# Gated attention of eight batches on one core: a state per head for the second half of the sequence, the norm weight on GpSimd

## The chip, the cores and the metric

The kernel runs on one core of one Trainium2 chip. What counts is the device time of one execution in microseconds. The text calls the engines PE (TensorE), DVE (VectorE), ACT (ScalarE), POOL (GpSimd) and SP (SyncE, which here only issues DMAs), as the profile does. Each engine runs its own list of instructions in order, and semaphores tie the lists together.

## What is computed

x and ctx have 8 batches of 512 tokens of 512 numbers, in 4 heads of 128. Queries are the layer-normed x; keys and values are both ctx. Everything is float32.

```
ig, fg = gates from (q, k, v), per token and head
cum    = cumsum(log_sigmoid(fg))
log_D[s, t] = cum[s] - cum[t] + ig[t]        for t <= s
D      = exp(log_D - max_t log_D)
C      = (q k^T / sqrt(128)) * D
Cn     = C / (max(|sum_t C|, exp(-max log_D)) + 1e-6)
h      = Cn v ;  normed per head, times (1 + ln_weight)
x      = x + tanh(g_xattn) * h
x      = x + tanh(g_ffn) * mixture_of_8_experts(layernorm(x), top 2, with a capacity)
```

Because log_D splits into a part of s and a part of t, the kernel computes D as exp(cols[t] - maxima[s]), where cols[t] is ig[t] - cum[t] and maxima[s] is the running maximum of cols up to s.

## The kernel before

The program has three stages. Attention of the eight batches takes the first 310 us or so, routing (ranks, tables, gathers) goes to about 370 us, and the eight experts take the rest. The change touches attention alone.

Attention is a software pipeline over batches. Every engine has a function `slot(b)` that lists its work of one slot in an order written out by hand: the attention of batch b, the front (norm of x, transposes, gates) of b+1 and b+2, the back (norm of heads, residual, second norm, router) of b-1 and b-2. A token tile is 128 tokens, so a batch has four (t = 0 to 3). A head's work in a slot is:

- ACT, `exponentials(b, h)`, L1052: four ACTIVATEs write decay tile t for the queries from t*128 on, 512, 384, 256 and 128 columns. The maxima come over a DMA that broadcasts a row to 128 partitions (`spread_maxima`, L449), after `store_maxima` (L442).
- POOL, `mask(b, h)`, L611: one affine_select zeroes what lies above the diagonal in the four diagonal blocks (512 columns).
- PE, `scores(b, h)`, L782: four products of k and q with the same four widths into PSUM.
- DVE, `weigh(b, h)`, L1413: four operations multiply decay by the scores.
- PE, `outputs(b, h)`, L791: ten pairs (query tile, earlier key tile) of 129 columns each; ACT copies the result in `copy_head`, L1058.

Around it, in the order of the slot, stand on ACT the copies of transposes (`copy_front` L1033 for b+1 and b+2, `copy_back` L1064 for b-2), `normalise_heads(b-1, 0)` before `copy_gates` (L1073) and `normalise_heads(b-1, 1)` before `exponentials(b, 3)`, both L1082. On PE stand `turn_front` (L730), `turn_back` (L810), `gate_products` (L744), `fold_gates` (L751), `router_products` (L818), `gate_sums` (L757, L760) and `turn_gates` (L767). On DVE a slot is: head statistics (L1425), weigh 0, `back_stats`, `front_stats` (L1356), `back_norm`, weigh 1, `front_norm` (L1365), residual half 0, `gates_first` (L1381), head statistics, `gate_logs`, weigh 2, `gate_columns`, `gate_maxima` (L1399), residual half 1, weigh 3, `second_stats` (L1356), `copy_logits`, `gate_tops`, head statistics, `second_norm` (L1365). A residual half is two multiplications of the heads by the norm weight (L1463) and two additions onto x (L1468). `turn_back` of the next slot waits for the xn that `second_norm` writes, and ACT's first `copy_back` waits for it. In the slot of the last batch ACT also runs `lows` (L1140, one-hot rows for routing), `lows(0, 2)` right behind `exponentials(b, 0)`.

On SP, nine small stores of zeros into padding rows (L484 to L491) stand ahead of `slot(-1)`, whose first entry is `load_front(1)` (L423, x of batch 1) and whose last is `store_maxima(0)`; `slot(0)` begins with `spread_maxima(0)`.

Of the kernel before, what the change touches and what calls it, by code (L numbers as in the profile page):

```python
# [27 lines left out]
P = 128  # L28
# [31 lines left out]
CTX_BUFS = 3  # L60
START = 3
# [18 lines left out]
def build(nc, x, ctx_in, g_xattn, g_ffn, w_ig, b_ig, w_fg, b_fg, ln_w, w_router, w1, b1, w2, b2, out):  # L80
# [9 lines left out]
    with stack:  # L90
# [81 lines left out]
        decay = [sb(f"decay{p}", [P, ST, S], F32, a_mem) for p in range(2)]  # L172
# [52 lines left out]
        heads_normed = sem("heads_normed")  # L225
        abs_made = sem("abs_made")
# [14 lines left out]
        scored = sem("scored")  # L241
        head_summed = sem("head_summed")
# [72 lines left out]
        def back_ps(t, spread):  # L315
# [5 lines left out]
        SCORE_ORDER = [0, 1, 3, 2]  # L321
        MADE = [1, 3, 3, 4]
        READ = [-3, -1, -1, 0]
        NEEDED = [1, 2, 4, 4]
        score_ps = [PS[:, SCORE, 0:S], PS[:, SCORE + 1, 0:S - P], PS[:, SCORE + 2, 0:S - 2 * P],
                    PS[:, SCORE + 1, S - P:S]]

# [91 lines left out]
        def _(sp):  # L419
# [63 lines left out]
            load_ctx(1)  # L483
            sp.dma_start(xn_dram[TOK:TOK + P, :], zeros[:, :]).then_inc(xn_stored, 16)  # L484
# [8 lines left out]
            for b in range(-1, B):  # L493
                slot(b)
# [81 lines left out]
        def _(pool):  # L576
# [29 lines left out]
            def mask(b, h):  # L606

                wait_past(pool, decay_made, at(b, 4, h + 1))
                diag = decay[h % 2][:, :, :].rearrange("p t s -> p (t s)")
                diag = bass.AP(diag.tensor, diag.offset, [list(diag.ap[0]), [S + P, ST], [1, P]])  # L610
# [98 lines left out]
        def _(pe):  # L709
# [67 lines left out]
            def scores(b, h):  # L777
                p = b % 2
                for place, t in enumerate(SCORE_ORDER):

                    wait_past(pe, scored, at(b, 16, 4 * h + READ[place]))
                    T.matmul(score_ps[t], kT[p][:, h, t * P:(t + 1) * P], qT[p][:, h, t * P:S],  # L782
                             start=True, stop=True).then_inc(scores_made, 1)

            def outputs(b, h):
                p = b % CTX_BUFS
                wait_past(pe, head_copied, at(b, 4, h))
                for s in range(ST):
                    pe.wait_ge(scored, at(b, 16, 4 * h + NEEDED[s]))
                    for t in range(s + 1):  # L790
                        ins = T.matmul(head_ps[:, s, 0:DH + 1], decay[h % 2][:, t, s * P:(s + 1) * P],  # L791
                                       vs[p][:, t, h, 0:DH + 1], start=(t == 0), stop=(t == s))
# [1049 lines left out]
```

## Time and profile before

| | us |
|---|---|
| median of 3 runs | 1904.91 (1904.54 to 1905.46) |
| the profiled execution, whole | 1903.81 |
| its span | 1902.1 |
| PE busy in the span | 1808.4 |
| DVE busy | 1279.3 |
| ACT busy | 1100.7 |
| POOL busy | 689.4 |

The span begins with the first instruction; 1.7 us of the profiled execution lie outside it. Busy time of PE is modelled, and an engine that is busy 95% of the span is a fact about the experts first: they are four fifths of the time. For the change, the attention slots have to be read by themselves, from one `second_norm` to the next.

### The profile page before, as it was taken

How to read it: one execution, taken by the hardware profiler on the slowest of the kernel's cores; microseconds unless marked ns; L12 is line 12 of the kernel's file. 1: busy time of each engine (PE TensorE's matmuls, PEld its weight loads, DVE VectorE, ACT ScalarE, POOL GpSimd, SP SyncE). 2: the span in 40 equal slices, each digit the busy share in tenths (PEclk: the TensorE clock that was granted, in tenths of full speed). 3: DMA queues.
4: the chain of work that ended last, by engine and by line, in shares of the span. 5: the costliest groups of instructions: out<-in, count | busy, mean ns of one | idle time of the engine just before them, and what ended most of it. 6: DMA issues, size and time to landing. Idle time of an engine off the chain costs nothing.

```text
span 1902.1 us, 29803 instructions
## 1 busy us (share of the span) xinstructions
PE 1808.4 (95%) x11068; PEld 1568.3 (82%) x11068; DVE 1279.3 (67%) x2890; ACT 1100.7 (58%) x2022; POOL 689.4 (36%) x507
## 2 busy tenths in 40 slices
PE   5999986699999999999999999999999999999997
PEld 3777765688888888888888888888888888888886
DVE  3799978786657665766576657665766576667551
ACT  3668667665555555555655565556555655565542
POOL 1101110425343533353435333533353435343333
PEclk8999987699999999999999999999999999999999
DMA  5364624525555555555555555555555555555544
GB/s 187 99 224 175 210 101 126 135 54 112 98 117 100 109 100 115 102 109 101 112 103 110 100 112 102 113 97 113 102 113 98 112 102 112 100 111 93 96 74 58
DMA packets 177777, 214.41 MB, mean 113 GB/s; under 512 B 20464, under 2 KB 102512, under 8 KB 176608
## 3 DMA queue, kind: packets, MB, share of 16 engines
q0 software_dynamic: 50176, 90.77, 31.4%
q1 hardware_dynamic: 127456, 121.74, 20.5%
q8 instruction: 88, 1.44, 0.3%
q14 instruction: 57, 0.47, 0.1%
HBM read 123.10 MB, written 89.34 MB: 112 GB/s over the span
## 4 chain that ended last, share of the span: by engine, by line
PE 85%; DVE 8%; ACT 3%; issue 2%; DMA 1%; SPq 1%; POOL 1%; POOLq 0%; DVEq 0%; ACTq 0%
PE PS L964 41%; PE PS L942 35%; PE PS L791 2%; PE PS L920 2%; PE PS L782 2%; DVE stats L1356 1%; PE PS L810 1%; DVE decay L1413 1%; PE PS L730 1%; DVE x_lo L1701 1%; DVE stats L1425 1%; DVE xn L1365 1%; DVE x_back L1468 1%; PE PS L744 1%; DVE heads L1463 1%
## 5 line engine op out<-in xcount | busy, mean ns | idle before, releaser
L644 POOL DMA_INDIRECT out_dram<-y_out,rows_now x288 | 484.0, 1681 | 813.0 <-ACT y_out L1272 734.8
L942 PE MATMUL PS<-x_hi,w_hi 128*128 128x270 f32 x1792 | 520.0, 290 | 6.2 <-DVE x_lo L1701 4.3
L942 PE MATMUL PS<-x_lo,w_hi 128*128 128x270 f32 x1792 | 516.5, 288 | 0.0
L942 PE MATMUL PS<-x_hi,w_lo 128*128 128x270 f32 x1792 | 516.2, 288 | 0.0
L964 PE MATMUL PS<-w_hi,h_hi 128*120 128x512 f32 x1152 | 458.0, 398 | 6.7 <-DVE h_lo L1708 6.7
L964 PE MATMUL PS<-w_lo,h_hi 128*120 128x512 f32 x1152 | 453.8, 394 | 0.0
L964 PE MATMUL PS<-w_hi,h_lo 128*120 128x512 f32 x1152 | 453.2, 393 | 0.0
L942 PEld LDWEIGHTS PS<-x_hi,w_hi 128*128 128x128 f32 x1792 | 339.3, 189 | 31.2 <-issue 4.6
L942 PEld LDWEIGHTS PS<-x_lo,w_hi 128*128 128x128 f32 x1792 | 340.2, 190 | 21.0
L942 PEld LDWEIGHTS PS<-x_hi,w_lo 128*128 128x128 f32 x1792 | 339.0, 189 | 0.0
L964 PEld LDWEIGHTS PS<-w_hi,h_lo 128*120 128x120 f32 x1152 | 208.9, 181 | 58.8
L964 PEld LDWEIGHTS PS<-w_hi,h_hi 128*120 128x120 f32 x1152 | 209.1, 182 | 41.8 <-DVE h_lo L1708 6.1
L964 PEld LDWEIGHTS PS<-w_lo,h_hi 128*120 128x120 f32 x1152 | 209.1, 182 | 32.0
L1272 ACT ACTIVATE y_out<-PS,weight_now 120x512 f32<-120x512 f32 x216 | 148.7, 688 | 86.7 <-PE PS L964 86.7
L1722 DVE TENSOR_TENSOR c_rows<-PS,c_rows 128x270 f32<-128x270 f32 x256 | 112.3, 439 | 123.6 <-PE PS L942 119.9
L1708 DVE TENSOR_TENSOR h_lo<-h_raw,h_hi 128x540 fp32r<-128x540 f32 x256 | 183.1, 715 | 12.1 <-ACT h_hi L1241 12.1
L1722 DVE TENSOR_TENSOR c_top<-PS,c_first 128x270 f32<-128x270 f32 x256 | 111.9, 437 | 112.9 <-PE PS L942 112.5
L1241 ACT ACTIVATE h_raw<-c_rows,b_now 128x540 f32<-128x540 f32 x128 | 95.3, 745 | 150.8 <-DVE c_rows L1722 150.8
L1722 DVE TENSOR_TENSOR c_top<-PS,c_top 128x270 f32<-128x270 f32 x256 | 110.8, 433 | 97.7 <-PE PS L942 97.7
L1241 ACT ACTIVATE h_raw<-c_top,b_now 128x540 f32<-128x540 f32 x128 | 95.7, 748 | 108.7 <-DVE c_top L1722 108.1
L1229 ACT CAST w_hi<-w_raw 128x512 fp32r<-128x512 f32 (+1 forms) x192 | 129.1, 689 | 36.2 <-DVE w_raw L1660 27.5
L1672 DVE TENSOR_TENSOR w_lo<-w_raw,w_hi 128x512 fp32r<-128x512 f32 (+1 forms) x192 | 147.7, 771 | 0.1
(194 smaller groups left out, 2283.2 us busy)
## 6 DMA issues: line engine op xcount, KB each, us to landing
w_raw<-in_L_ffn_W_dram SPq DMA_DIRECT2D x128, 256.0 KB, 4.0
w_raw<-in_L_ffn_W_dram SPq DMA_DIRECT2D x64, 512.0 KB, 4.5
x_front<-in_x_dram SPq DMA_DIRECT2D x8, 1024.0 KB, 7.0
vs<-in_ctx_dram SPq DMA_DIRECT2D x32, 256.0 KB, 4.9
maxima<-maxima_rows SPq DMA_DIRECT2D x8, 1024.0 KB, 4.6
x_back<-in_x_dram SPq DMA_DIRECT2D x8, 1024.0 KB, 8.8
out_dram<-x_back SPq DMA_DIRECT2D x8, 1024.0 KB, 6.8
xn_rows<-xn SPq DMA_DIRECT2D x8, 1024.0 KB, 7.5
```

What stands on the lines that cost most here:

```text
L644: G.indirect_dma_start(out=out[:, :], out_offset=bass.IndirectOffsetOnAxis(ap=rows_now[0:RT, u % HI:u % HI + 1], axis=0), in_=y_out[0:RT, ...
L782: T.matmul(score_ps[t], kT[p][:, h, t * P:(t + 1) * P], qT[p][:, h, t * P:S], start=True, stop=True).then_inc(scores_made, 1)
L791: ins = T.matmul(head_ps[:, s, 0:DH + 1], decay[h % 2][:, t, s * P:(s + 1) * P], vs[p][:, t, h, 0:DH + 1], start=(t == 0), stop=(t == s))
L920: ins = T.transpose(PS[:, XB + n % 2, k * P:k * P + RT], gathered[0:RT, s, k * P:(k + 1) * P], ident[0:RT, 0:RT])
L942: ins = T.matmul(product_at(k, i), w[:, slot, a, kt * P:(kt + 1) * P], v[:, side, x, kt, :], start=(kt == 0 and n == 0), stop=(kt == 1 and ...
L964: ins = T.matmul(PS[0:RT, YB + u % 2, :], tile_of_h(h, i, t), w[:, pair % 4, j, :], start=(i == 0 and n == 0), stop=(i == 3 and n == 2))
L1229: A.copy(w1_hi[:, p % 4, a:z, :], w1_raw[:, p % 4, a:z, :]).then_inc(w1_upper, 1)
L1241: ins = A.activation(dst[:, 2 * (k % 2) + row, halves, :], src, ACT.Gelu, bias=b1_now[:, 2 * pair_of(k) + row:2 * pair_of(k) + row + 1])
L1272: A.activation(mine, src, ACT.Copy, scale=weight_now[0:RT, u % HI:u % HI + 1]).then_inc(y_ready, 1)
L1672: ins = V.tensor_tensor(w1_lo[:, p % 4, a:z, :], w1_raw[:, p % 4, a:z, :], w1_hi[:, p % 4, a:z, :].bitcast(F32), ALU.subtract)
L1708: V.tensor_tensor(h_lo[:, 2 * (k % 2) + row, halves, :], h_raw[:, 2 * (k % 2) + row, halves, :], h_hi[:, 2 * (k % 2) + row, halves, :].bit ...
L1722: V.tensor_tensor(dst, product_at(k, i), other, ALU.add).then_inc(c_made, 1)
```

## The change

- Queries of the second half (tokens 256 to 511) no longer meet the keys of the first half one by one. For each head a state is made: the sum over the first 256 tokens of k times (v and 1), each token weighted by exp(cols[t] - maxima[255]). A query of the second half takes its faded copy, q times exp(maxima[255] - maxima[s]), times that state.
- So decay has 256 and 128 columns per key tile instead of 512, 384, 256, 128. `exponentials` writes 256, 128, 256, 128; `scores` makes 256, 128, 256, 128 in two PSUM groups; `weigh` is two DVE operations, of 512 and 256 elements; `outputs` has six pairs and two products with the state.
- New: `weight_logs` (DVE, first in the slot, waits for the maxima), `exp_weights` (ACT, 8 elements, behind `exponentials(b, 0)`), `weigh_values` (POOL, two multiplications of 520 elements, behind mask 0), `exp_fade` (ACT, two ACTIVATEs of 256 elements for each pair of heads, in two places), `fade_queries` (POOL, one multiplication of 512 elements for each pair), `states` (PE, four products of 129 columns for each pair), `copy_state` (ACT, 258 elements for each pair).
- The multiplication by the norm weight goes from DVE to POOL (`weigh_heads`, two of 512 elements for each half) for all batches but the last.
- DVE's residual half 0 moves behind `gate_maxima`, half 1 behind weigh 3.
- On SP, `slot(-1)` moves ahead of the nine stores into padding rows.

The core of the diff:

```diff
@@ sync
             load_ctx(1)
+            slot(-1)
             sp.dma_start(xn_dram[TOK:TOK + P, :], zeros[:, :]).then_inc(xn_stored, 16)
...
-            for b in range(-1, B):
+            for b in range(0, B):
                 slot(b)
@@ gpsimd
+            def weigh_values(b):
+                pool.wait_ge(front_copied, at(b, 8, 8))
+                pool.wait_ge(w_made, at(b, 1, 1))
+                wait_past(pool, state_made, at(b, 2, 0))
+                for t in range(2):
+                    each = w_first[:, t, :].rearrange("p (h o) -> p h o", o=1).to_broadcast([P, NH, VW])
+                    ins = G.tensor_tensor(v_first[:, t, :, :], vs[b % CTX_BUFS][:, t, :, :], each, ALU.mult)
+                ins.then_inc(v_weighed, 1)
+            def fade_queries(b, r):
+                pool.wait_ge(fade_made, at(b, 2, r + 1))
+                wait_past(pool, head_summed, at(b, 4, 0))
+                mine = slice(2 * r, 2 * r + 2)
+                G.tensor_tensor(q_faded[:, mine, :], qT[b % 2][:, mine, HALF:S], fade[:, mine, :], ALU.mult).then_inc(q_scaled, 1)
+            def weigh_heads(b, half):
+                pool.wait_ge(heads_normed, at(b, 2, half + 1))
+                hs = heads[b % 2]
+                for t in range(half * ST // 2, (half + 1) * ST // 2):
+                    ins = G.tensor_tensor(hs[:, t, :, 0:DH], hs[:, t, :, 0:DH], gvec[:, :].rearrange("p (h c) -> p h c", h=NH), ALU.mult)
+                ins.then_inc(heads_weighed, 1)
             def slot(b):
-                if there(b):
-                    for h in range(NH):
-                        mask(b, h)
+                mask(b, 0)
+                weigh_values(b)
+                fade_queries(b, 0)
+                mask(b, 1)
+                when(b - 1, weigh_heads, 0)
+                mask(b, 2)
+                fade_queries(b, 1)
+                when(b - 1, weigh_heads, 1)
+                mask(b, 3)
@@ tensor
             def scores(b, h):
-                for place, t in enumerate(SCORE_ORDER):
-                    wait_past(pe, scored, at(b, 16, 4 * h + READ[place]))
-                    T.matmul(score_ps[t], kT[p][:, h, t * P:(t + 1) * P], qT[p][:, h, t * P:S],
-                             start=True, stop=True).then_inc(scores_made, 1)
+                for v in range(2):
+                    wait_past(pe, scored, at(b, 2 * NH, 2 * h + v - 1))
+                    for u in range(2):
+                        t = 2 * u + v
+                        ins = T.matmul(score_ps[v][:, u, :], kT[p][:, h, t * P:(t + 1) * P], qT[p][:, h, t * P:(u + 1) * HALF],
+                                       start=True, stop=True)
+                    ins.then_inc(scores_made, 1)
@@ tensor, slot
                 when(front, turn_front, 6)
+                when(b, states, 0)
                 when(front, turn_front, 7)
...
                 when(b, outputs, 1)
+                when(b, states, 1)
@@ scalar, slot
                 when(b, exponentials, 0)
+                when(b, exp_weights)
                 if b == B - 1:
                     lows(0, 2)
                 when(last, copy_back, 0, False)
                 when(front, copy_front, 3)
+                when(b, exp_fade, 0)
...
                 when(front, copy_front, 6)
+                when(b, copy_state, 0)
...
                 when(b, copy_head, 0)
+                when(b, exp_fade, 1)
                 when(back, normalise_heads, 0)
...
                 when(b, copy_head, 1)
+                when(b, copy_state, 1)
@@ vector
             def weigh(b, h):
                 dve.wait_ge(decay_masked, at(b, 4, h + 1))
-                for place, t in enumerate(SCORE_ORDER):
-                    dve.wait_ge(scores_made, at(b, 16, 4 * h + MADE[place]))
-                    d = decay[h % 2][:, t, t * P:S]
-                    V.scalar_tensor_tensor(d, score_ps[t], SCORE_SCALE, d, ALU.mult, ALU.mult).then_inc(scored, 1)
+                for v, d in enumerate((decay_even(h), decay_odd(h))):
+                    dve.wait_ge(scores_made, at(b, 2 * NH, 2 * h + v + 1))
+                    V.scalar_tensor_tensor(d, score_ps[v], SCORE_SCALE, d, ALU.mult, ALU.mult).then_inc(scored, 1)
@@ vector, slot
+                when(b, weight_logs)
...
-                when(back, residual, 0, chain)
...
                 when(front, gate_maxima)
+                when(back, residual, 0, chain)
+                when(b, weigh, 3)
                 when(back, residual, 1, chain)
-                when(b, weigh, 3)
```

## Rows read from the trace of the kernel before

**Rows 1.** The page: busy time of each engine, share of the span.

```profile
PE 1808.4 (95%) x11068; PEld 1568.3 (82%) x11068; DVE 1279.3 (67%) x2890; ACT 1100.7 (58%) x2022; POOL 689.4 (36%) x507
```

**Rows 2.** Windows by slot: length, busy PE PEld DVE ACT POOL, clock, DMA share, GB/s.

```profile
102.10:136.60 34.50, 31.25 (x216) 24.90 (x215) 31.28 (x102) 24.55 (x60) 3.31 (x4) 0.95 0.55 187
...
168.80:201.00 32.20, 30.17 (x217) 23.38 (x216) 30.58 (x98) 24.22 (x60) 3.31 (x4) 1.00 0.56 196
...
233.20:268.00 34.80, 32.36 (x230) 24.56 (x228) 29.10 (x95) 24.44 (x59) 4.58 (x5) 1.00 0.37 134
268.00:303.00 35.00, 27.81 (x170) 22.86 (x170) 27.31 (x80) 23.92 (x59) 2.56 (x4) 0.85 0.20 70
```

**Rows 3.** Chain of waits in a steady slot: start us, length us, what.

```profile
203.37 0.67 PE PS L810 x4
...
222.79 1.10 issue
...
226.79 1.59 DVE decay L1413 x4
...
235.53 0.04 issue
```

**Rows 4.** Timeline of ACT in that slot: start, length, work, idle before it.

```profile
204.06 0.58 ACT L1064 COPY xnT<-PS 128x512 f32<-128x512 f32 x1 [1.09 <-PE PS L810]
...
218.70 0.58 ACT L1069 COPY logit_rows<-PS 128x512 f32<-128x512 f32 x1 [0.86 <-PE PS L818]
...
222.63 1.90 ACT L1052 ACTIVATE decay<-maxima,cols 128x512 f32<-128x512 f32 x4
```

**Rows 5.** Groups by shape, slot at 168.8 us: busy us, mean ns, idle before.

```profile
L791 PE MATMUL PS<-vs,decay 128*128 128x129 f32 x80 | 9.8, 278 | 0.0
...
L1052 ACT ACTIVATE decay<-maxima,cols 128x512 f32<-128x512 f32 x4 | 2.9, 731 | 0.0
...
L1413 DVE SCALAR_TENSOR_TENSOR decay<-PS,decay 128x512 f32<-128x512 f32 x4 | 2.7, 680 | 0.0
L1463 DVE TENSOR_TENSOR heads<-heads,gvec 128x512 f32<-128x512 f32 x4 | 2.5, 675 | 0.0
...
L1052 ACT ACTIVATE decay<-maxima,cols 128x128 f32<-128x128 f32 x4 | 1.6, 398 | 0.0
...
L1413 DVE SCALAR_TENSOR_TENSOR decay<-PS,decay 128x128 f32<-128x128 f32 x4 | 1.1, 279 | 0.0
```

**Rows 6.** Timelines of POOL and DVE: a mask alone, a mask beside DVE's multiplications.

```profile
45.48 0.63 POOL L611 TENSOR_SCALAR_AFFINE_SELECT decay<-decay 128x512 f32<-128x512 f32 x1 [40.03 <-ACT decay L1052]
...
256.81 2.08 POOL L611 TENSOR_SCALAR_AFFINE_SELECT decay<-decay 128x512 f32<-128x512 f32 x1 [5.90 <-ACT decay L1052]
...
257.73 1.69 DVE L1463 TENSOR_TENSOR heads<-heads,gvec 128x512 f32<-128x512 f32 x2
```

**Rows 7.** Timelines of SP's queue and DVE at the start.

```profile
12.26 1.92 SPq L484 DMA_DIRECT2D xn_rows<-zeros  x1
...
18.52 0.46 SPq L423 DMA_DIRECT2D x_front<-in_x_dram  x1
...
38.79 0.32 SPq L449 DMA_DIRECT2D maxima<-maxima_rows  x1
...
25.26 2.47 DVE L1356 BATCH_NORM_STATS2 stats<-x_front 128x6 f32<-128x512 f32 x4 [6.45 <-DMA x_front<-in_x_dram]
```

**Rows 8.** Timelines of DVE and PE: first weighing and last norm of slot 1.

```profile
73.14 1.68 DVE L1413 SCALAR_TENSOR_TENSOR decay<-PS,decay 128x512 f32<-128x512 f32 x4 [1.92 <-POOL decay L611]
...
105.22 0.66 PE L810 MATMUL PS<-ident,xn 128*128 128x128 f32 x4 [1.51 <-DVE xn L1365]
```

**Rows 9.** Windows of 4 us around that wait, columns as in Rows 2.

```profile
103.00:107.00 4.00, 1.80 (x14) 1.25 (x12) 4.00 (x11) 2.13 (x6) 0.77 (x1) 1.00 1.03 323
107.00:111.00 4.00, 3.97 (x21) 3.97 (x22) 3.79 (x18) 2.73 (x5) 0.00 (x0) 0.57 1.02 341
```

**Rows 10.** Timeline of ACT: the first one-hot rows of the last batch's slot.

```profile
268.79 1.28 ACT L1140 ACTIVATE one_lo<-iota_p,rb 128x128 f32<-128x128 f32 x4 [1.17 <-DVEq L1533]
```

More of the change, by code:

```diff
@@ L60 @@
 CTX_BUFS = 3
+HALF = S // 2
 START = 3
@@ L225, in build @@
         heads_normed = sem("heads_normed")
+        heads_weighed = sem("heads_weighed")
         abs_made = sem("abs_made")
@@ L785, in outputs, with states @@
+            def states(b, r):
+                pe.wait_ge(v_weighed, at(b, 1, 1))
+                wait_past(pe, state_copied, at(b, 2, r))
+                for i in range(2):
+                    h = 2 * r + i
+                    for t in range(2):
+                        ins = T.matmul(state_ps[:, i, :], vs[b % CTX_BUFS][:, t, h, 0:DH], v_first[:, t, h, 0:DH + 1],
+                                       start=(t == 0), stop=(t == 1))
+                ins.then_inc(state_made, 1)
             def outputs(b, h):
-                p = b % CTX_BUFS
+                values = vs[b % CTX_BUFS]
+                mine = decay[h % 2]
@@ L787, in outputs @@
                 wait_past(pe, head_copied, at(b, 4, h))
[L788 to L792, printed above, removed]
+                for s in (0, 2, 1, 3):
+                    u, v = s // 2, s % 2
+                    pe.wait_ge(scored, at(b, 2 * NH, 2 * h + v + 1))
+                    T.matmul(head_ps[:, s, 0:DH + 1], mine[:, u, v * P:(v + 1) * P], values[:, 2 * u, h, 0:DH + 1],
+                             start=True, stop=(s == 0))
+                    if v == 1:
+                        ins = T.matmul(head_ps[:, s, 0:DH + 1], mine[:, u, HALF:HALF + P], values[:, s, h, 0:DH + 1],
+                                       start=False, stop=(u == 0))
+                    if u == 1:
+                        pe.wait_ge(q_scaled, at(b, 2, h // 2 + 1))
+                        pe.wait_ge(state_copied, at(b, 2, h // 2 + 1))
+                        ins = T.matmul(head_ps[:, s, 0:DH + 1], q_faded[:, h, v * P:(v + 1) * P], state[:, h, 0:DH + 1],
+                                       start=False, stop=True)
@@ L1051, in exponentials, with exp_weights, exp_fade, copy_state @@
                 for t in range(ST):
-                    ins = A.activation(decay[h % 2][:, t, t * P:S], maxima[p][:, h, t * P:S], ACT.Exp,
-                                       bias=cols[p][:, t, h:h + 1], scale=-1.0)
+                    u, v = t // 2, t % 2
+                    place = decay_odd(h)[:, u, :] if v else decay_even(h)[:, u, :]
+                    ins = A.activation(place, maxima[p][:, h, t * P:(u + 1) * HALF], ACT.Exp, bias=cols[p][:, t, h:h + 1], scale=-1.0)
                 ins.then_inc(decay_made, 1)
+            def exp_weights(b):
+                act.wait_ge(w_logged, at(b, 1, 1))
+                wait_past(act, v_weighed, at(b, 1, 0))
+                A.activation(w_first[:, :, :], w_log[:, :, :], ACT.Exp).then_inc(w_made, 1)
+            def exp_fade(b, r):
+                wait_past(act, q_scaled, at(b, 2, r - 1))
+                for h in range(2 * r, 2 * r + 2):
+                    ins = A.activation(fade[:, h, :], maxima[b % 2][:, h, HALF:S], ACT.Exp, bias=maxima[b % 2][:, h, HALF - 1:HALF], scale=-1.0)
+                ins.then_inc(fade_made, 1)
+            def copy_state(b, r):
+                act.wait_ge(state_made, at(b, 2, r + 1))
+                wait_past(act, head_summed, at(b, 4, 0))
+                A.activation(state[:, 2 * r:2 * r + 2, 0:DH + 1], state_ps, ACT.Copy, scale=SCORE_SCALE).then_inc(state_copied, 1)
             def copy_head(b, h):
```

50 lines of the change are left out of this document (36 added, 14 removed).

## The prediction

> **What bounds the kernel now.** I read the page first: PE is busy 95% of the span [rows 1], but that is the experts, which the change leaves alone. Then the windows by slot: a steady attention slot lasts 32.2 us, and DVE has 30.58 us of work in it, PE 30.17, ACT 24.22, POOL 3.31 [rows 2]. With lists that run in order, sums like these say who could bound, not who does. So I read the chain of waits. It starts when the xn of an earlier batch is ready at 203.3 us, runs on PE to 222.8, then on DVE (maximum scan, residual half 1, weigh 3 at 226.79, statistics, second norm) to 235.53, the next xn [rows 3]: 32.2 us. The timeline of ACT shows a second path beside the first half of it: from the first `copy_back` at 204.06 to the end of the second half's head norms at 222.63, 18.57 us, of which ACT is idle about 1.1 us (0.86 waiting for the router, and one pause of 0.26) [rows 4]. PE and ACT arrive together. Whoever relieves PE and DVE alone leaves ACT.
>
> **What DVE and PE lose.** A weighing goes from 1280 elements in four operations to 768 in two. DVE takes (680 - 279)/384 = 1.04 ns an element [rows 5]; four take 1.59 us in the chain [rows 3], two by the slope about 0.95: 0.65 saved, 2.6 us a slot. The norm weight takes 4 x 0.63 = 2.5 us off DVE (675 ns each, overlapping by a little, [rows 5]); `weight_logs` adds about 0.15. So DVE falls to some 26 us with its small pauses. On PE a score loses 512 of 1280 columns; a pass of 129 columns occupies about 0.11 us (the chain's ten pairs in two passes take 2.2), so 512 columns in two passes are 0.85 us, 3.4 us for four heads. Outputs drop from ten products to eight, 0.45 us a head, 1.8 us; `states` adds eight products, 1.8 us (group of L791 in [rows 5]). PE nets -3.4 us. If either engine set the slot alone, it would shrink by 3.4 to 5 us.
>
> **What ACT gains and loses.** Slope (731 - 398)/384 = 0.87 ns an element [rows 5]; a 256-column operation occupies 0.40 us, a 128-column one 0.29. `exponentials` falls from 1.82 to 1.38 us, -0.44 for each head. `exp_fade` adds 4 x 0.40 = 1.6, `copy_state` 2 x 0.3, `exp_weights` 0.2. Between the first `copy_back` and the end of the head norms lie two `exponentials` (1 and 2), all the fades and both state copies: 17.45 us of work - 0.9 + 1.6 + 0.6 = 18.75. `exp_weights` waits for DVE's `weight_logs`, which stands behind `second_norm`; it fits into the 0.7 us in which ACT waits for the first transposes anyhow [rows 3, 4]. For `copy_state` ACT waits for PE, and PE for POOL; behind that wait are queued the last two copies and `exponentials(b, 1)`. I put 0.3 us of waits. The head norms then end at 0.75 + 18.75 + 0.3 = 19.8 us behind xn, where they ended at 19.3.
>
> **What stands behind it.** The new mask 3 is queued on POOL behind `weigh_heads` of the same half, which starts when those norms end; weigh 3 waits for the mask, and residual half 1 is now behind weigh 3. So: two multiplications on POOL, one mask, then DVE. No row shows a GpSimd multiplication. Below, it is the mask alone, 512 elements and one input, 0.63 us; above, a mask beside DVE's multiplications, 2.08 us [rows 6]. I take 1.2: two inputs are twice the words of the undisturbed mask, and that row is the nearer. Two are 2.4, the mask 0.7, to 22.9. DVE's residual half 0 has just been moved to this very place (it starts behind the scan at about 19.9), and DVE's operations with two SBUF inputs and POOL's hold each other up: two multiplications took 1.69 us beside that mask and it 2.08 [rows 6]. I add 0.6 us: weigh 3 starts at 23.5, where it was 226.79 - 203.3 = 23.5 before. Then weigh 0.95, two additions 1.25, and as before from 228.4 to 235.5, 7.1 us [rows 3]: 32.8. **A steady slot goes from 32.2 to 32.8 us**: 5 us of DVE work are gone and nothing of it arrives. DVE meanwhile waits some 2 us at `gates_first`, which was covered by residual half 0 and now is not.
>
> The Trainium skill, GPSIMD Engine Reference, section "Elementwise — side-by-side cycle accounting", measures 4497 ns for 2048 float32 elements; a quarter is an estimate of 1.1 us, and the slot would come to 32.6. The Trainium skill's section "Engine selection" there advises against elementwise work on GpSimd, which speaks against this move. The Trainium skill, SBUF — State Buffer, "Who interferes with whom" says that such an operation and a two-input one of DVE block each other whole; the trace agrees in kind, 2.08 against 0.63 us [rows 6].
>
> **The clock.** PE now stands still longer: about 2.6 us before DVE's `copy_logits` frees its transposes and 1.6 us more before xn. In slot 1 to 2 a wait of 1.51 us on the same xn [rows 8] is followed by a stretch at a granted clock of 0.57, so part of it at 1.2 GHz [rows 9]. There ACT reached `exponentials(b, 1)` 1.5 us later than in a steady slot. A fall costs between 0 (ACT's added work covers the slower transposes) and 1.5 us a slot; I expect falls and take 0.6, as ACT has 1.1 us of new work in that stretch. Slots 2 to 7: +3.6 us.
>
> **The other slots.** *Start:* SP issues `load_front(1)` at about 12.6 instead of 18.52, and DVE's wait of 6.45 us for it goes; by the chain of gates the maxima are made 2.9 us earlier. But the nine stores, 6.3 us of issue (12.26 to 18.52 [rows 7]), or 4.2 if each takes 0.46, now stand between `store_maxima(0)` and `spread_maxima(0)`, and their 1.5 MB go ahead of it: first exponentials +1.0 us (0 to 3). *Slot 0* has no back and PE bounds it: -3.4 of PE work, +1 for waiting on POOL's values and fades before `outputs(0, 0)`, so -2.4. *Slot 1* has no `copy_back`; ACT starts with DVE and DVE bounded: 32.0 us of DVE from weigh 0 to xn [rows 8]. By the same walk it now takes 29.6: -2.4. *Slot 2*, with its fall, is long already [rows 2]: 32.8 against 33.7 from xn to xn, -0.9. *Slots 3 to 5*: 3 x 0.6 = +1.8. *Slot 6* (34.8 us [rows 2]) adds token ranking to DVE, whose selection now falls into DVE's new waits: -1.2. *Slot 7:* `lows(0, 2)`, 3.7 us on ACT from 268.79 [rows 10], ran before xn; now it is queued behind `exp_weights`, which waits for `weight_logs` behind `second_norm`. ACT starts its copies 3.3 us later, half of which was slack: +1.9. Sum: 1.0 - 2.4 - 2.4 - 0.9 + 1.8 - 1.2 + 1.9 + 3.6 = **+1.4 us**. The experts and the routing see no change but their start. On the profiled 1903.8 that is 1905.2; the median of the runs is 1.1 above, so 1904.9 + 1.4 = **1906.3 us**.
>
> **Rivals.**
> *A, the clock falls in full* (slower). For it: the new pauses are longer than the one of 1.51 us. Against: ACT's new work covers PE there. At 1.5 us in six slots instead of 0.6: +5.4, 1911.7. It decides slower as soon as a fall costs over 1.0 us a slot.
> *B, POOL is dear* (slower). At 2.08 us a multiplication, weigh 3 starts 1.8 us later in each slot, and PE waits for the values before `states`, 0.8 us more, which ACT passes on: +2.6 in six slots, 15.6, 1922. For it: the contended row [rows 6]. Against: DVE's two-input work is only a few us in a slot. Full blocking in the place of residual half 0 alone is the 0.6 us already in the sum.
> *C, POOL is cheap* (faster). At 0.63 us and no mutual blocking, `exponentials(b, 3)` end last at 21.1, weigh 3 starts at 21.9: 31.2 a slot, and -1.5 in seven slots with no falls: 1906.3 - 10.5 - 3.6 = 1892; with POOL at 0.9, about 1898.
> *D, the lists do set the slot* (faster). Had I overlooked slack on ACT, slots would shrink by PE's 3.4 us: some 1885. Against: ACT's 17.45 us of work in 18.57.
>
> **Chances.** Forecast 0.46, A 0.20, B 0.14, C 0.14, D 0.06. A measurement tells 0.2%, 3.8 us, from no change. The forecast falls mostly within it. Faster 0.19, same 0.46, slower 0.35. The range, leaving out D, the far half of B and the far end of C: 1895 to 1919.
>
> **What would show it.** Right: steady slots of 32.5 to 34 us with DVE at 26 us busy; weigh 3 released by the mask, the mask queued behind `weigh_heads`; DVE waiting at `gates_first` for PE; `lows(0, 2)` behind `weight_logs`. Wrong: slots near 29 us, a GpSimd multiplication far from 1.2 us, or a granted clock of 1.00 in all slots. If ACT is idle over 2 us between the first copy and the head norms, my path is the wrong one.

## The result, and the profile after

The changed kernel takes **1918.91 us** (median, 1917.03 to 1923.07), the kernel before beside it 1904.72: ratio 1.0074, 95% interval 1.0062 to 1.0086. It is **slower by 0.74%, 14.2 us**. The profiled execution took 1919.93 us with a span of 1918.2, against 1903.8 and 1902.1 before: 16.1 us more.

The page's busy line, to be held against [rows 1]:

```profile
PE 1795.0 (94%) x11068; PEld 1575.6 (82%) x11068; DVE 1260.7 (66%) x2806; ACT 1106.6 (58%) x2078; POOL 766.4 (40%) x567
```

PE has 13.4 us less to do, DVE 18.6 less, POOL 77 more, and the kernel is longer. The windows from one xn to the next (columns as in [rows 2]), slots 2 to 7:

```profile
105.57:141.34 35.77, 30.75 (x216) 26.53 (x216) 28.83 (x88) 25.19 (x66) 13.49 (x12) 0.88 0.51 179
141.34:175.48 34.14, 28.55 (x215) 24.24 (x214) 28.22 (x89) 25.13 (x66) 13.25 (x12) 0.95 0.55 190
175.48:210.15 34.67, 29.57 (x217) 25.13 (x216) 28.73 (x89) 25.13 (x66) 13.30 (x12) 0.90 0.49 167
210.15:244.58 34.43, 29.76 (x220) 25.50 (x219) 28.50 (x88) 25.12 (x67) 13.40 (x12) 0.90 0.51 187
244.58:282.71 38.13, 27.50 (x224) 23.21 (x222) 29.82 (x97) 23.30 (x62) 14.10 (x13) 0.94 0.31 112
282.71:320.34 37.63, 25.51 (x170) 23.20 (x170) 22.71 (x73) 25.58 (x69) 11.21 (x11) 0.82 0.24 80
```

Three things are to be seen in the row of 34.43 us. No engine is full: PE works 29.8 us of it and DVE 28.5. The granted clock is 0.90, where the steady slot of [rows 2] had 1.00. And POOL works 13.4 us, where it had 3.3.

From the ends of `second_norm` in both traces (before: 105.16, 138.91, 171.11, 203.32, 235.52, 272.90, 307.68) the 16.1 us of the profiled executions divide so: start to first exponentials -0.7; slot 0 0.0; slot 1 +1.1; slot 2 +2.0; slots 3 to 5 +6.6; slot 6 +0.75; slot 7 +2.85; behind the last xn +3.4, of which 1.0 until the first gather. The other 2.4 stand in code that the change leaves alone, and that stretch, from first gather to the end, lies between 1548.3 and 1551.2 us in all kernels of this study, with the kernel before at its low end. Most likely it is scatter between executions; no run was made to show that.

A steady slot is 34.4 us instead of 32.2 (forecast: 32.8, and 0.6 for the clock). The chain of waits of the slot that begins at 210.15 (start us, length us, what):

```profile
210.76 0.45 PE PS L880 x4
...
225.28 1.04 PE PS L888 x8
226.32 0.02 issue
226.34 0.59 ACT logit_rows L1161
...
227.29 3.09 ACT heads L1174 x8
230.38 0.07 issue
230.45 4.04 POOL heads L651 x2
234.48 0.60 POOL decay L626
235.08 0.02 issue
...
236.13 1.21 DVE x_back L1575 x2
237.34 0.02 issue
237.36 2.48 DVE stats L1453 x4
```

Up to 227.3 it is the chain of [rows 3], on PE. Then it takes the way that was forecast: head norms, POOL's two multiplications, the mask, weigh 3, addition. But the multiplications last 4.04 us, not 2.4. The timelines of POOL and DVE there show what ran beside them:

```profile
223.78 2.33 POOL L651 TENSOR_TENSOR heads<-heads,gvec 128x512 f32<-128x512 f32 x2 [4.94 <-ACT heads L1174]
...
230.45 4.04 POOL L651 TENSOR_TENSOR heads<-heads,gvec 128x512 f32<-128x512 f32 x2 [2.51 <-ACT heads L1174]
...
225.31 0.19 DVE L1478 TENSOR_TENSOR g_pre<-PS,gate_bias 128x32 f32<-128x32 f32 x1 [2.20 <-PE PS L798]
225.54 0.60 DVE L1480 SCALAR_TENSOR_TENSOR g_t<-g_pre 128x16 f32<-128x16 f32 x1
...
231.19 2.25 DVE L1575 TENSOR_TENSOR x_back<-x_back,heads 128x512 f32<-128x512 f32 x2
235.11 1.02 DVE L1517 SCALAR_TENSOR_TENSOR decay<-PS,decay 128x512 f32<-128x512 f32 x2 [1.67 <-POOL decay L626]
```

Half 0's pair meets only a small operation of DVE and takes 2.33 us, 1.17 each. Half 1's pair meets residual half 0 on DVE, which the change moved to this place: 4.04 us for the pair and 2.25 for the two additions, whose twins at 236.04 us take 1.28. A run below takes the two apart.

### The profile page after: what moved, and what is told of

The parts are those of the page before. It is cut to its first block, busy times and chain, and to the rows that moved or that the text cites. A ratio compares the mean times of both kernels' runs of the same rounds, so it can differ in the third digit from the quotient of the medians.

```text
span 1918.2 us, 29965 instructions
## 1 busy us (share of the span) xinstructions
PE 1795.0 (94%) x11068; PEld 1575.6 (82%) x11068; DVE 1260.7 (66%) x2806; ACT 1106.6 (58%) x2078; POOL 766.4 (40%) x567
## 4 chain that ended last, share of the span: by engine, by line
PE 83%; DVE 7%; ACT 5%; POOL 2%; issue 1%; DMA 1%; SPq 0%; POOLq 0%; DVEq 0%; ACTq 0%
PE PS L1036 41%; PE PS L1014 34%; ACT heads L1174 2%; PE PS L992 2%; POOL heads L651 1%; DVE stats L1453 1%; PE PS L777 1%; DVE x_lo L1809 1%; PE PS L831 1%; PE PS L853 1%; DVE x_back L1575 1%; DVE stats L1529 1%; PE PS L880 1%; PE PS L842 1%; PE PS L791 0%
## 5 line engine op out<-in xcount | busy, mean ns | idle before, releaser
L691 POOL DMA_INDIRECT out_dram<-y_out,rows_now x288 | 489.1, 1698 | 811.7 <-ACT y_out L1369 731.6
```

Of the source, the lines that this page charges most:

```text
L691: G.indirect_dma_start(out=out[:, :], out_offset=bass.IndirectOffsetOnAxis(ap=rows_now[0:RT, u % HI:u % HI + 1], axis=0), in_=y_out[0:RT, ...
```

## The experiments

All carry out the reference's computation but for two, where it is said. "Slot" is the mean of slots 3 to 5, from xn to xn, in the one profiled execution of each kernel: 32.20 us before, 34.41 after. The diffs are cut, "..." marks what is left out, and each is against the kernel that its text names.

### The state alone, the norm weight alone

The changed kernel with all multiplications by the norm weight back on DVE and both residual halves in their old places, so that of the change the state per head is left, with the new orders on SP and ACT. The diff is against the changed kernel:

```diff
-                if b < B - 1:
-                    dve.wait_ge(heads_weighed, at(b, 2, half + 1))
...
-                when(b - 1, weigh_heads, 0)
...
+                when(back, residual, 0, chain)
                 when(front, gates_first, chain)
...
-                when(back, residual, 0, chain)
+                when(back, residual, 1, chain)
                 when(b, weigh, 3)
-                when(back, residual, 1, chain)
```

> The state alone: the multiplication by the norm weight back on DVE and both residual halves in their old places; scores, decay, states, fades and SP's order as in the changed kernel. Theory 1 (the time is lost on the way from ACT's head norms through GpSimd's two multiplications and the mask queued behind them to weighing 3): a steady slot, xn to xn, of 31 to 32 us instead of 34.4, total 1900 to 1906 us. Theory 2 (the state's own work on ACT and the slower PE clock cost the time): the slot stays above 33.5 us and the total above 1912 us.

Measured: 1912.63 us, ratio 1.0039 (1.0024 to 1.0053), slot 33.39. That is close to theory 2: the time is over its 1912 us, the slot just under its 33.5.

The kernel before with `weigh_heads` on POOL and the new order of DVE, without the state; the diff is against the kernel before:

```diff
+                when(b - 1, weigh_heads, 0)
                 mask(b, 2)
+                when(b - 1, weigh_heads, 1)
                 mask(b, 3)
...
-                when(back, residual, 0, chain)
                 when(front, gates_first, chain)
...
-                when(back, residual, 1, chain)
+                when(back, residual, 0, chain)
                 when(b, weigh, 3)
+                when(back, residual, 1, chain)
```

> The kernel before with only the norm weight on GpSimd and the residual halves in their new places, without the state. Theory 1: a steady slot of 34 to 35 us, because two multiplications (2.3 us alone, up to 4 beside DVE's additions) and the mask stand between ACT's head norms and weighing 3; total 1917 to 1922 us. Theory 2: DVE has 2.5 us less to do and the state is what costs, so the slot is at or below 32.2 us and the total at most 1906 us.

Measured: 1914.93 us, ratio 1.0056 (1.0040 to 1.0073), slot 33.81. The direction is that of theory 1, but both numbers fall short of it. Each part alone costs, 7.7 and 10.0 us beside the 1904.94 of the kernel before, and together 14.2 rather than 17.7. What the state delays is in DVE's timeline of the first of the two runs (first group), beside the same work in the kernel before:

```profile
218.89 1.29 DVE L1565 TENSOR_TENSOR heads<-heads,gvec 128x512 f32<-128x512 f32 x2 [0.65 <-ACT heads L1172]
220.22 1.74 DVE L1570 TENSOR_TENSOR x_back<-x_back,heads 128x512 f32<-128x512 f32 x2
...
222.10 1.02 DVE L1478 SCALAR_TENSOR_TENSOR g_t<-g_pre 128x16 f32<-128x16 f32 x1
```

```profile
215.78 1.28 DVE L1463 TENSOR_TENSOR heads<-heads,gvec 128x512 f32<-128x512 f32 x2
217.10 1.73 DVE L1468 TENSOR_TENSOR x_back<-x_back,heads 128x512 f32<-128x512 f32 x2
218.75 0.18 DVE L1381 TENSOR_TENSOR g_pre<-PS,gate_bias 128x32 f32<-128x32 f32 x1
218.96 0.18 DVE L1383 SCALAR_TENSOR_TENSOR g_t<-g_pre 128x16 f32<-128x16 f32 x1
```

Counted from xn (204.48 and 203.32), half 0's multiplication starts at 14.4 us with the state and at 12.5 without: ACT now has the fades and a state copy ahead of the head norms. In the old order the gates are queued behind that multiplication, so `g_t` starts 17.6 us behind xn instead of 15.6 and is itself stretched to 1.02 us; ACT's softplus and second norms wait for it. The change's new order takes the multiplication and the addition out of the way of the gates. That this delay is the whole 1.2 us of the slot is read from the timelines, not tested.

### No norm weight on POOL

The changed kernel, with POOL signalling without multiplying. It leaves out the norm weight of batches 0 to 6:

```diff
-                hs = heads[b % 2]
-                for t in range(half * ST // 2, (half + 1) * ST // 2):
-                    ins = G.tensor_tensor(...)
-                ins.then_inc(heads_weighed, 1)
+                pool.sem_inc(heads_weighed, 1)
```

> The changed kernel without the multiplication by the norm weight for batches 0 to 6 (GpSimd only raises the semaphore); the output lacks that factor. Theory 1: mask 3 now waits for ACT's fourth exponentials alone, 1.5 us behind the head norms instead of 4.0, DVE's additions go back to 1.3 us a pair; slot 31.8 us, total about 1902 us, not below 1898 since ACT's list still bounds the first 20 us of a slot. Theory 2: the slot stays above 33.5 us.

Measured: 1905.05 us, ratio 1.0005 (0.9995 to 1.0015), slot 32.32. Theory 1 came true but for 0.5 us of the slot and 3 us of the whole. POOL's two pairs of multiplications make up nearly the whole loss, 2.1 of 2.2 us a slot. And this kernel multiplies by the norm weight on no engine, which was 2.5 us a slot of DVE's work in the kernel before, and still is no faster than it.

### Residual half 0 out of the way

The changed kernel with residual half 0 ahead of the gate columns, so that it doesn't meet POOL's second pair:

```diff
                 when(b, weigh, 2)
+                when(back, residual, 0, chain)
                 when(front, gate_columns)
                 when(front, gate_maxima)
-                when(back, residual, 0, chain)
                 when(b, weigh, 3)
```

> The changed kernel with residual half 0 moved from behind the maximum scan to behind weighing 2, so that DVE's two additions no longer run beside GpSimd's multiplications of half 1. Theory 1 with mutual blocking: GpSimd's pair takes 2.3 us instead of 4.0, weighing 3 starts 1.7 us earlier in each steady slot, slot 32.7 us, total about 1909 us. Without blocking (the pair takes 4 us by itself): pair and total stay at 4.0 and 1919 us.

Measured: 1917.89 us, ratio 1.0063 (1.0046 to 1.0080), slot 34.07. POOL's and DVE's timelines, and PE's last row, of the slot that begins at 209.54:

```profile
230.62 2.32 POOL L651 TENSOR_TENSOR heads<-heads,gvec 128x512 f32<-128x512 f32 x2 [2.51 <-ACT heads L1174]
...
228.99 1.28 DVE L1575 TENSOR_TENSOR x_back<-x_back,heads 128x512 f32<-128x512 f32 x2
...
233.84 1.02 DVE L1517 SCALAR_TENSOR_TENSOR decay<-PS,decay 128x512 f32<-128x512 f32 x2 [1.51 <-PE PS L831]
...
232.71 1.47 PE L831 MATMUL PS<-qT,kT 128*128 128x256 f32 x8
```

The blocking is shown: apart, the pair and the additions last 2.32 and 1.28 us. But only 0.34 of the 1.72 us arrives, and the traces say where the rest goes. The head norms end at 21.0 us behind xn instead of 20.2, which takes 0.8. The additions now stand ahead of the gate columns, so `turn_gates` and with it PE's scores come 1.7 us later behind xn, and weigh 3 waits for PE, 0.3 us beyond the end of the mask. And what comes earlier meets something else: the next batch's mask now runs beside `second_norm`, which takes 2.23 us (first line) where the changed kernel's takes 1.91 (second line), 0.3 more.

```profile
241.41 2.23 DVE L1462 TENSOR_SCALAR xn<-x_back,small 128x512 f32<-128x512 f32 x4
```

```profile
242.67 1.91 DVE L1462 TENSOR_SCALAR xn<-x_back,small 128x512 f32<-128x512 f32 x4
```

### Two places outside the steady slots

The changed kernel with `load_front(1)` ahead of the nine stores and `store_maxima(0)` behind them, and with `lows(0, 2)` of the last batch ahead of `exp_weights`:

```diff
             load_ctx(1)
-            slot(-1)
+            load_front(1)
             sp.dma_start(xn_dram[TOK:TOK + P, :], zeros[:, :])
...
+            store_maxima(0)
             for b in range(0, B):
...
+                if b == B - 1:
+                    lows(0, 2)
                 when(b, exp_weights)
```

> The changed kernel with two things in another place: on ScalarE `lows(0, 2)` of the last batch stands ahead of `exp_weights`, and on SyncE `load_front(1)` is issued ahead of the nine stores of zeros and `store_maxima(0)` behind them. Theory (the two places cost what the trace of the changed kernel shows: ScalarE waits 5.82 us for `w_log` at 282.82 with `lows` behind it, and the stores hold the first maxima): first exponentials 3.3 us earlier, at about 39.5 us, slot 7 shorter by 3.0 us, steady slots as they are (34.4 us), the whole about 6 us less than the changed kernel, some 1913. Rival (the gain is absorbed by what is late next, PE's first batch of transposes at the start and the head norms of slot 7): 3 us less or nothing, 1916 to 1919.

Measured: 1912.14 us, ratio 1.0028 (1.0018 to 1.0039), 6.8 us under the changed kernel, slot 34.37. First exponentials at 38.90 instead of 42.80, slot 7 34.78 instead of 37.63: the sizes that were expected, and all of it arrives.

### The clock

The changed kernel with products of no use in PE's three waits:

```diff
+                when(last, keep_busy, 5)
                 when(last, turn_back, 0, spread)
...
+                when(b, keep_busy, 8)
                 when(b, outputs, 3)
                 when(front, turn_maxima)
+                when(b - 1, keep_busy, 8)
```

> The changed kernel with products of no use (128x128 of the identity onto PSUM that is no longer read) in PE's three waits of a slot: 8 ahead of `outputs(b, 3)`, 8 behind `turn_maxima`, 5 ahead of the first `turn_back`, so that PE does not stand still. Theory A (the fall of the granted clock is a cost of its own, 0.6 us a slot as forecast): the granted clock stays at 1.00 in slots 2 to 5, steady slots 33.8 instead of 34.4, the whole 3 to 4 us less, about 1915. Rival A1 (the fall costs in full, 1.5 us): slots near 33.0, about 1910. Rival A2 (the slower transposes lie beside other work, or the useless products take as much as they give): slots stay at 34.3 or more, 1918 to 1921.

Measured: 1918.69 us, ratio 1.0064 (1.0049 to 1.0080), slot **34.43**. Its windows of slots 4 and 5 from xn to xn, and below them the stretch at the low level in the changed kernel:

```profile
177.73:212.16 34.43, 32.39 (x258) 27.98 (x258) 28.52 (x88) 25.05 (x66) 13.53 (x12) 1.00 0.51 188
212.16:246.59 34.43, 32.38 (x258) 27.98 (x258) 28.49 (x88) 25.04 (x66) 13.53 (x12) 1.00 0.49 171
```

```profile
237.30:244.40 7.10, 5.62 (x27) 5.04 (x27) 6.89 (x27) 3.92 (x11) 0.00 (x0) 0.54 0.87 292
```

The granted clock is 1.00, 2.4 GHz, in both slots, and the slot isn't shorter: rival A2. In the changed kernel PE waits 2.03 us for weigh 3 and 1.48 us for `copy_logits`, has a mean clock of 0.54 from 237.3 to 244.4 us, which is mostly 1.2 GHz, and starts `turn_back` at 244.89, 0.3 us behind xn. With the clock held, `turn_back` starts 0.06 us behind xn, and the head norms, the pair and weigh 3 all come 0.3 us earlier behind xn. The useless products are not what takes this back, for PE still waits for DVE behind them:

```profile
237.64 0.68 PE L858 MATMUL PS<-vs,decay 128*128 128x129 f32 x4 [0.15 <-DVE decay L1525]
...
242.39 1.06 PE L777 MATMUL PS<-ident,qn 128*128 128x128 f32 x8 [0.41 <-DVE logits L1601]
```

But the exponentials and the mask of the next batch come earlier too, and the mask now meets `second_norm`:

```profile
245.57 0.74 POOL L626 TENSOR_SCALAR_AFFINE_SELECT decay<-decay 128x512 f32<-128x512 f32 x1 [8.81 <-ACT decay L1134]
...
244.36 2.23 DVE L1470 TENSOR_SCALAR xn<-x_back,small 128x512 f32<-128x512 f32 x4
```

As in the run with residual half 0 out of the way, it takes 2.23 us where the changed kernel's takes 1.91: the 0.3 us are given back on DVE. The Trainium skill, TensorE: Matmul & The Clock Gate, section "Terms", estimates the penalty as the time at the low level by the share of the clock that is missing; here an estimate of 7.1 x 0.46 = 3.3 us a slot. By the runs the slot's own loss is 0.0 us: the slower products lay beside other engines' work.

### ScalarE as the bound

No norm weight on POOL as above, and from batch 1 on no exponentials in `exp_fade`: both are left out, and batch 0's fades serve for all.

```diff
+                if b > 0:
+                    act.sem_inc(fade_made, 1)
+                    return
                 for h in range(2 * r, 2 * r + 2):
```

> The kernel without GpSimd's norm weight (as in e4_no_weight; the multiplication of batches 0 to 6 is left out) and, from batch 1 on, without the eight exponentials of `exp_fade` (the fades of batch 0 are used for all), about 1.6 us of ScalarE a slot. Everything else as in the changed kernel. Theory (ScalarE's list, from the first copy to the end of the head norms, bounds the slot once the norm weight is out of the way): the head norms end 1.6 us earlier behind xn (18.6 instead of 20.2) and steady slots go from 32.2-32.6 to about 30.8, the whole to some 1896. Rival (VectorE or PE is late next, so that ScalarE's list has no weight of its own): slots stay at 32.0 to 32.6 and the time at 1904 to 1906.

Measured: 1903.14 us, ratio 0.9986 (0.9977 to 0.9996), slot 31.72, 0.6 under the run without norm weight instead of 1.6. Neither theory nor rival gave this number. ACT's list counts, but it is not the only path: in slot 3 it takes 153.24 - 134.76 = 18.5 us from the first copy to the start of the exponentials behind the head norms, instead of 19.0, and waits for PE and DVE in place of the fades.

### Back to DVE, in a better order

POOL multiplies half 0 alone, DVE half 1. The two changes of place from above are in this run and in the three that follow it. DVE's order against that of the changed kernel:

```diff
                 when(front, gate_columns)
-                when(front, gate_maxima)
                 when(back, residual, 0, chain)
-                when(b, weigh, 3)
+                when(front, gate_maxima)
                 when(back, residual, 1, chain)
+                when(b, weigh, 3)
```

> The changed kernel with GpSimd multiplying half 0 alone; VectorE multiplies half 1 itself, and its order is gate columns, residual half 0 (in the 0.7 us that it waits for `turn_gates`, and 0.5 us more), maximum scan, residual half 1 with its multiplication, weigh 3. The two changes of place of e5_lows_pads are in it too. Theory (the path behind the head norms set the slot: 4.0 us of multiplications on GpSimd and the mask behind them): mask 3 is no longer behind `weigh_heads`, the statistics of x_back start at about 24.9 us behind xn instead of 27.2, steady slots are 32.3 us, and with 6 us from the two places the whole is about 1902, 0.1 to 0.2% under the kernel before. Rival (the later maximum scan makes the next batch late, or PE becomes late as in e3): slots of 33.5 or more and 1908 to 1912.

Measured: 1906.19 us, ratio 1.0002 (0.9993 to 1.0011), slot 34.02, not 32.3: the slot of the rival, and a time between the two. In the slot that begins at 203.18 the statistics of x_back start 26.2 us behind xn, the head norms end at 21.0, and DVE waits 0.69 us for `turn_maxima`, which stands on PE behind `outputs(b, 3)`, and that behind weigh 3:

```profile
233.24 0.17 DVE L1502 TENSOR_TENSOR top_log<-g_cum,PS 128x16 f32<-128x16 f32 x1 [0.69 <-PE PS L821]
```

PE had waited 1.47 us for weigh 3 before these outputs and ran them at a low clock: they take 3.6 us (granted clock 0.58 from 229.2 to 233.2 us), where the run with residual half 0 out of the way has 2.0 us for the same outputs (1.00 from 234.8 to 237.2 us). So in this order a low clock does stand in front of a wait of DVE.

Next, weigh 3 between DVE's multiplication and its addition. The diff is against the run just told:

```diff
-                when(back, residual, 1, chain)
+                when(back, weigh_half, chain)
                 when(b, weigh, 3)
+                when(back, residual, 1, chain)
```

> As e8_split, but weigh 3 stands between VectorE's multiplication of half 1 and its addition, not behind both. Theory (in e8_split weigh 3 came so late that PE's `outputs(b, 3)` ran at the low clock and VectorE waited 0.7 to 0.9 us for `turn_maxima` behind it): weigh 3 starts 1.2 us earlier, that wait of VectorE falls to 0.1 us, steady slots go from 33.6-34.3 to about 33.0, the whole from 1906.2 to about 1902. Rival (the end of the head norms, 21.0 us behind xn, sets the slot and the wait lay beside it): slots within 0.2 us of those of e8_split, 1905 to 1907.

Measured: 1905.71 us, ratio 1.0002 (0.9994 to 1.0011), slot 33.02. The wait is gone and the slot 1.0 shorter, but the median only 0.5 us, within the spread of the runs: the profile shows the theory, the time doesn't. With useless products in PE's three waits in slots 2 to 5 besides (against the run just told, one place of three shown):

```diff
+                if 2 <= b <= 5:
+                    keep_busy(b, 7)
                 when(b, outputs, 3)
```

> As e9_between, and in slots 2 to 5 PE is given useless products in its three waits (7 ahead of `outputs(b, 3)`, 7 behind `turn_maxima`, 6 ahead of the first `turn_back`). Theory (the fall of the clock costs 0.6 to 0.9 us a slot, as between the changed kernel and e7_keep_busy): the granted clock is 1.00 in slots 2 to 5, these slots are 32.2 us, the whole 3 us under e9_between, about 1899, 0.3% under the kernel before. Rival (with a shorter tail PE's waits are shorter, and the products delay it as much as the clock gives): no less than e9_between.

Measured: 1905.21 us, ratio 0.9995 (0.9986 to 1.0004), slot 32.92 at a clock of 1.00, against 33.02, and not the 32.2 of the theory. (The gain of 0.6 to 0.9 us that the expectation ascribes to the first run with useless products was read from ends of xn that the borders of the windows cut; the full ends give none.) The clock costs next to nothing here too, though there was less to win: the same three slots without the useless products had 0.90, 0.95 and 1.00.

Last, half 0 too on DVE, in its wait at `gates_first`; POOL has nothing of the norm weight (against the run with weigh 3 between, without useless products):

```diff
-                when(b - 1, weigh_heads, 0)
...
+                if b >= 1:
+                    weigh_first(b - 1, chain)
                 when(front, gates_first, chain)
```

> As e9_between, but nothing of the norm weight is on GpSimd: VectorE multiplies half 0 too, in the 2.2 us in which it waits at `gates_first`, and adds it behind the gate columns. Theory (GpSimd's multiplication of half 0 lies beside other work and VectorE's would lie in a wait, so where half 0 is multiplied doesn't matter): within 0.15% of e9_between. Rival (half 0's norms end too late for that wait, 13.5 to 14.4 us behind xn, and the product of 1.3 us pushes the gates): slots 0.5 us longer, the whole 3 us more. Second rival (fewer GpSimd operations stretch VectorE's small ones less): 1 to 3 us less.

Measured: **1901.31 us**, ratio 0.9976 (0.9967 to 0.9985), slot 32.35: 4.4 us under the run with half 0 on POOL. The second rival came true, and further than it said. DVE's gates with POOL's pair beside them (first group), and without:

```profile
213.34 2.33 POOL L652 TENSOR_TENSOR heads<-heads,gvec 128x512 f32<-128x512 f32 x2 [4.96 <-ACT heads L1174]
...
215.10 0.60 DVE L1480 SCALAR_TENSOR_TENSOR g_t<-g_pre 128x16 f32<-128x16 f32 x1
...
216.88 0.65 DVE L1484 SCALAR_TENSOR_TENSOR g_log<-g_pre,g_t 128x16 f32<-128x16 f32 x1 [0.39 <-ACT g_t L1110]
```

```profile
209.35 1.29 DVE L1563 TENSOR_TENSOR heads<-heads,gvec 128x512 f32<-128x512 f32 x2 [0.61 <-ACT heads L1173]
...
211.23 0.18 DVE L1479 SCALAR_TENSOR_TENSOR g_t<-g_pre 128x16 f32<-128x16 f32 x1
...
212.94 0.24 DVE L1483 SCALAR_TENSOR_TENSOR g_log<-g_pre,g_t 128x16 f32<-128x16 f32 x1 [0.75 <-ACT g_t L1109]
```

Two operations of 16 elements are 0.42 and 0.41 us longer beside POOL, and both are on the way to the second norms; together that is about the 0.7 us by which the slot is shorter, which is read from the timelines and not tested by itself. Against the run with no multiplications at all (32.32) DVE's four cost nothing in a slot.

### Whose lead is it?

The kernel before with the start's edit alone:

```diff
             load_ctx(1)
+            load_front(1)
             sp.dma_start(xn_dram[TOK:TOK + P, :], zeros[:, :])
...
-            for b in range(-1, B):
+            store_maxima(0)
+            for b in range(0, B):
```

> The kernel before with the start alone in another place: SyncE issues `load_front(1)` ahead of the nine stores of zeros and `store_maxima(0)` behind them. It asks whether e11_all_dve (1901.3, 4.6 us under the kernel before) owes its lead to the state and VectorE's order or to this edit alone. Theory (the start is worth on this kernel what it is on the changed one): VectorE's wait of 6.45 us for x_front goes, first exponentials 3.5 us earlier, at about 40.0 us, slots as before (32.2 us), the whole 3 to 4 us less, about 1902, so that the state by itself gives under 1 us. Rival (the first slots, bound by PE here, absorb it): the first exponentials earlier but the xn of slot 1 less than 1.5 us earlier, the whole 1904 to 1906, and the lead of e11_all_dve is the state's and the order's.

Measured: **1900.46 us**, ratio 0.9972 (0.9961 to 0.9984), slot 32.20, first exponentials at 39.10 instead of 43.49. The rival is out (the xn of slot 1 comes 4.6 us earlier), and the lead of the run above is the start's. With that start, the state in DVE's best order found here (1901.31) and the kernel before without it (1900.46) stand level: their intervals overlap. The profiles alone would mislead here: the one of the run above is its fastest execution, 1898.09 us, and reaches the first gather at 347.58 us, against 350.40 in this one. The simpler kernel is the one to keep.

## Where the prediction was right and where it was wrong

**What failed is the size of POOL's step.** Forecast 1906.3, 1.4 us slower, with "same" likeliest; measured 1918.9, 14.2 us slower. That lies in the range of 1895 to 1919 by 0.1 us, which is luck: the sum had put 3.6 us for the clock that the runs don't show, and without them it would have been lower still. Of the signs named, the releasers came true; the slot (34.4, not up to 34) and DVE's busy time (28.5 us, not 26) did not. The slot that begins at 210.15, step by step behind xn:

| step | forecast | measured |
|---|---|---|
| head norms end | 19.8 | 20.2 |
| two multiplications on POOL, with blocking | 2.4 + 0.6 | 4.1 |
| mask | 0.7 | 0.6 |
| weigh 3 starts | 23.5 | 24.96 |
| weigh and addition | 2.2 | 2.25 |
| statistics to xn | 7.1 | 7.2 |
| slot | 32.8 | 34.4 |

- *The path was right*: ACT, POOL's pair, the mask behind it, weigh 3, addition. DVE waits 2.20 us at `gates_first`, as said. The price of an undisturbed multiplication was right: 1.17 us, forecast 1.2. The estimate of 1.1 from the Trainium skill, GPSIMD Engine Reference, section "Elementwise — side-by-side cycle accounting", is near it too.
- *The blocking was mis-sized*: 0.6 us taken, 1.7 measured (4.04 - 2.33). The text put full blocking "in the place of residual half 0" at 0.6. But two additions stand there, 1.28 us by themselves, and POOL's pair lost even 0.4 more than that, which no run explains. [rows 6] had shown what a pair of DVE's can cost POOL: the mask there was 2.08 - 0.63 = 1.45 us longer, and the sum should have gone by it. At 2.02 us a multiplication this is close to rival B's 2.08, by another road: B blamed DVE's two-input work in general.
- *Small operations were missing from the sum.* Beside POOL's new work DVE's operations of 16 elements with two inputs in SBUF take 0.6 to 1.2 us instead of 0.17. The text priced none of those that POOL would now hold. In the main this is also why DVE is 2.1 us less busy in a slot (30.58 to 28.50) and not 5: in this slot the residual and four such small operations are 3.8 us longer than by themselves.
- *The clock*: the falls came as forecast, some 7 us of each slot, and were worth 0.0 to 0.1 us a slot instead of 0.6. The +3.6 us of the sum were wrong, and rival A with them. "ACT's added work covers the slower transposes", the lower bound, is the nearest to what the runs show, though they show as well a 0.3 us that DVE takes back.
- *Slots 0 to 2*: -5.7 us forecast, +3.1 measured. In slot 0 ACT waits 1.35 us for the state and PE reaches `outputs(0, 0)` 6.8 us behind the first exponentials (49.61), where it was 4.3 (47.76); PE's shorter lists give that back by the end of the slot, and no more; the forecast had put the wait at 1 us of 3.4. In slots 1 and 2 the same POOL step stands in the tail as in the others, which the walk by DVE's savings left out: the pair of half 1 takes 3.70 and 4.03 us there.
- *Start*: +1.0 forecast, -0.7 measured. The stores did go between, 4.4 us of issue (the lower bound was 4.2), but the maximum scan came 4.1 us earlier, not 2.9. The run that moves them shows what this place is worth on the changed kernel: 3.9 us.
- *Slot 7*: +1.9 forecast, +2.85 measured, and 2.85 came back when `lows` was moved. *Slot 6*: -1.2 against +0.75.

Over slots 3 to 5 the forecast was +1.8 us, and 1.8 more for the clock; measured +6.6.

**What stays open.** Why POOL's pair lost 1.7 us to additions of 1.28. Why taking the fades away gave 0.6 us and not 1.6 was read from one timeline, not tested. Why the slots without POOL's pair alternate (32.06, 32.94, 32.06) wasn't tried.

## What to carry to other kernels

In these runs an elementwise step was cheap on POOL only where DVE had nothing with two SBUF inputs beside it, and that includes DVE's smallest operations: price the neighbours, not the step. When a blocking is removed by moving an operation, ask whose input it now delays and what the work that comes earlier will meet; here later head norms, PE's scores and a mask beside `second_norm` kept 80% of the gain away. And test a gain against the kernel before with the incidental edit alone: here the medians give all of it to that edit and none to the new algorithm.

## What the runs showed of the hardware that was not expected

- DVE operations of 16 elements beside a GpSimd operation, in the slot that begins at 210.15 of the changed kernel:

```profile
211.88 0.18 DVE L1540 SCALAR_TENSOR_TENSOR small<-heads 128x16 f32<-128x16 f32 x1
211.98 1.05 DVE L1542 TENSOR_TENSOR small<-stats 128x16 f32<-128x16 f32 x1
212.95 0.18 DVE L1543 TENSOR_TENSOR small<-stats 128x16 f32<-128x16 f32 x1
213.05 0.18 DVE L1544 TENSOR_TENSOR small<-stats 128x16 f32<-128x16 f32 x1
213.26 1.23 DVE L1545 TENSOR_TENSOR small<-small,expneg 128x16 f32<-128x16 f32 x1
```

```profile
210.88 2.10 POOL L636 TENSOR_TENSOR v_first<-vs,w_first 128x520 f32<-128x520 f32 x2
213.19 1.27 POOL L644 TENSOR_TENSOR q_faded<-qT,fade 128x512 f32<-128x512 f32 x1 [0.21 <-ACT fade L1139]
```

The 1.05 and 1.23 us end as POOL's operations do (at 212.98 and 214.46): the short one waits for the long one. Where POOL's operation was already half done, as in the lines on `g_t` and `g_log` above, it was 0.60 and 0.65 us. The Trainium skill, SBUF — State Buffer, "Who interferes with whom", says that a two-input operation of DVE and one of GpSimd lock each other out; the trace agrees, and shows that the price is what is left of the other's length, not one's own.
- Holding PE's clock at 2.4 GHz (granted 1.00) through slots of which some 7 us had run at a mean of 0.54 left the slot as it was, 34.43 against 34.41 us.
- DVE's `second_norm`, four operations with one tensor input, took 1.91 us by itself and 2.23 us with a GpSimd mask of 0.74 us beside it, in two kernels.
- A GpSimd multiplication of 520 elements whose second input is one value repeated took 1.06 us (median of 16 in the changed kernel). Of 512 elements with two full inputs the one onto the heads took 1.18 us at the least (28 of them), the one onto the queries 1.27 (median of 16).
